# One 512-column product for the high and low parts of V and of the second-layer weights, halves added on VectorE

**Profiler page.** The page is one execution under the profiler, slowest core; times in us unless marked ns, Lnnn a source line. Parts: engine busy times, 40 slices in busy tenths (PEclk is TensorE's granted clock), DMA queues, the critical chain, the costliest instruction groups (busy, mean ns, idle before and its releaser), DMA issues.

```text
span 1161.0 us, 21809 instructions
## 1 busy us (share of the span) xinstructions
PE 1110.4 (96%) x8062; PEld 1100.6 (95%) x8062; DVE 890.0 (77%) x2296; ACT 542.1 (47%) x1129; POOL 460.8 (40%) x795
## 2 busy tenths in 40 slices
PE   6689999999999999999999995699999999999998
PEld 6689999999999999999999995699999999999998
DVE  5857787777778877777777553488888888888885
ACT  3224333433443334343334332666666666666752
POOL 4324333343334443343333323344544454444541
PEclk9689999999999999999999996799999999999999
DMA  5000000000000000000000000503030312303000
GB/s 163 1 1 1 1 1 2 1 1 1 1 1 1 1 1 1 1 1 1 1 2 1 1 1 9 164 24 99 28 104 19 108 35 89 101 31 98 28 26 26
DMA packets 39146, 34.28 MB, mean 30 GB/s; under 512 B 12467, under 2 KB 34691, under 8 KB 39043
## 3 DMA queue, kind: packets, MB, share of 16 engines
q1 hardware_dynamic: 39043, 32.91, 9.1%
HBM read 23.88 MB, written 9.02 MB: 28 GB/s over the span
## 4 chain that ended last, share of the span: by engine, by line
PE 93%; DVE 2%; DMA 1%; SPq 1%; ACT 1%; issue 1%; POOL 0%; DVEq 0%; ACTq 0%
PE ps L1170 44%; PE ps L1239 20%; PE ps L1390 18%; PE ps L1109 9%; DMA posb<-in_L_tok_pos 1%; PE ps L1176 1%; PE ps L1177 1%; DMA b_sb<-in_L_ffn_b 0%; PE ps L1258 0%; DVE xn L788 0%; SPq L370 0%; SPq L365 0%; DVE w_lo L960 0%; POOL Z L475 0%; DVE vf L804 0%
## 5 line engine op out<-in xcount | busy, mean ns | idle before, releaser
L1239 PE MATMUL ps<-V_hi,PT_hi 128*128 128x256 f32 (+3 forms) x648 | 183.9, 284 | 0.0
L1239 PE MATMUL ps<-V_lo,PT_hi 128*128 128x256 f32 (+3 forms) x648 | 183.7, 284 | 0.0
L1239 PE MATMUL ps<-V_hi,PT_lo 128*128 128x256 f32 (+3 forms) x648 | 183.7, 283 | 0.0
L583 ACT ACTIVATE probs<-ps,smax 128x1101 f32<-128x1101 f32 (+1 forms) x72 | 85.0, 1180 | 191.5 <-DVE smax L840 191.5
L1390 PE MATMUL ps<-w_hi,h_hi 128*128 128x256 f32 (+1 forms) x576 | 165.9, 288 | 0.0
L1390 PE MATMUL ps<-w_lo,h_hi 128*128 128x256 f32 (+1 forms) x576 | 162.2, 282 | 0.0
L1390 PE MATMUL ps<-w_hi,h_lo 128*128 128x256 f32 (+1 forms) x576 | 161.9, 281 | 0.0
L677 ACT ACTIVATE gel<-ps,b_cur 128x384 f32<-128x384 f32 (+1 forms) x192 | 106.4, 554 | 99.9 <-PE ps L1170 85.1
L1170 PE MATMUL ps<-xT_hi,G_hi 128*128 128x368 f32 (+1 forms) x432 | 150.1, 347 | 1.3 <-DVE G_lo L825 1.3
L983 DVE TENSOR_TENSOR h_lo<-gel,h_hi 128x384 fp32r<-128x384 f32 (+1 forms) x192 | 119.3, 661 | 32.5 <-ACT h_hi L680 31.9
L1170 PE MATMUL ps<-xT_lo,G_hi 128*128 128x368 f32 (+1 forms) x432 | 143.7, 333 | 0.0
(11 more groups left out here) (177 smaller groups left out, 2877.5 us busy)
## 6 DMA issues: line engine op xcount, KB each, us to landing
w_raw<-in_L_ffn_W SPq DMA_DIRECT2D x32, 512.0 KB, 5.4
out<-yb SPq DMA_DIRECT2D x64, 128.0 KB, 1.7
b_raw<-in_L_ffn_b SPq DMA_DIRECT2D x16, 128.0 KB, 6.0
img<-in_x SPq DMA_DIRECT2D x2, 784.0 KB, 5.3
posb<-in_L_tok_pos SPq DMA_DIRECT2D x1, 1024.0 KB, 9.0
Z<-in_txt SPq DMA_DIRECT2D x1, 616.0 KB
out<-yb SPq DMA_DIRECT2D x8, 77.0 KB
wq_sb<-in_L_attn_Wq SPq DMA_DIRECT2D x1, 256.0 KB, 6.3
```

Source lines behind the costliest of these rows:

```text
L583: act.activation(probs[0:r, 0:S].rearrange("p (a b) -> p a b", b=SW), scores[0:r], ACT.Exp, bias=smax[0:r, j, 2:3], scale=SCALE, accum_out ...
L1239: m = pe.matmul(ps[0:r, OB, 0:D], PT[0:kr, kt, 0:r], v_at(V, b, kt, kr), start=(n == 0), stop=(n == 3 * NT - 1))
```

**Starting point.**

- time, median of 3 (lowest to highest): 1159.78 us (1158.37 to 1161.21)
- profiled execution, its own time: 1163.29 us
- its span in the profile: 1161.0 us
- TensorE matmuls (PE) busy: 1110.4 us, 96%, 8,062 instructions
- TensorE weight loads (PEld) busy: 1100.6 us, 95%
- VectorE (DVE) busy: 890.0 us, 77%
- ScalarE (ACT), GpSimd (POOL) busy: 542.1 us (47%), 460.8 us (40%)
- chain of waits: PE 93%, DVE 2%, all else 5%
- of it by line: L1170 44%, L1239 20%, L1390 18%, L1109 9%
- idle time of PE before L1239 and L1390: 0.0 us
- granted TensorE clock, mean: 0.973 of full
- stage 60 to 700 us: PE busy 636.71 us, DVE busy 487.41 us
- stage 730 to 1145 us: PE busy 408.34 us, DVE busy 343.69 us

**Reference program.**

```python
h = concatenate([patches(x) @ W.T + b + pos, txt], axis=1)        # 8 x 1101 x 256
s = layernorm(h)
q, k, v = s @ Wq.T + bq, s @ Wk.T + bk, s @ Wv.T + bv
mask = (q[:, :, 0] != 0) & (k[:, :, 0] != 0)                      # of the row
prob = where(mask, softmax(q @ k.T / 16), 0)
h = h + (prob @ v) @ Wo.T + bo
x = layernorm(h)
# the router takes the mean of x over an image's tokens: 2 of 8 experts for each image, weights w
y = sum(w[e] * (gelu(x @ W1[e] + b1[e]) @ W2[e] + b2[e]) for e in the 2 experts)
h = h + layernorm(y + x) * gamma + beta
```

**Modification.** V's high and low parts become the two halves of one buffer, and so do those of the second-layer weights. For a high left-hand part, one product reads both halves and fills a whole PSUM bank of 512 columns: high x high in one half, high x low in the other. The product of the low left-hand part goes to the half that belongs to high x high. At the last slice the order of the two is turned round, so that the last product covers the whole bank. VectorE adds the two halves to the residual in two passes, with a semaphore between them.

```diff
--- before.py
+++ after.py
@@ -103,8 +103,8 @@
         imp = sb("imp", [P, 2, SIDE, 2, PD], F32R, wl)
         img = sb("img", [P, 2, PATCH * IMG], F32, wl)
         wl.close()
-        V_hi = sb("V_hi", [P, 2 * NT, D], F32R, ph)
-        V_lo = sb("V_lo", [P, 2 * NT, D], F32R, ph)
+        V_all = sb("V_all", [P, 2, 2 * NT, D], F32R, ph)
+        V_hi, V_lo = V_all[:, 0], V_all[:, 1]
         PT_hi = sb("PT_hi", [P, NT, P], F32R, ph)
         PT_lo = sb("PT_lo", [P, NT, P], F32R, ph)
         G_hi = sb("G_hi", [P, DH, CW], F32R, ph)
@@ -140,8 +140,8 @@
         raw = ExitStack()
         w2_raw = sb("w2_raw", [P, 2 * TOPK, FQ, D], F32, raw)
         raw.close()
-        w2_lo = sb("w2_lo", [P, 2 * TOPK, FQ, D], F32R, ff)
-        w2_hi = sb("w2_hi", [P, 2 * TOPK, FQ, D], F32R, ff)
+        w2_all = sb("w2_all", [P, 2, 2 * TOPK, FQ, D], F32R, ff)
+        w2_lo, w2_hi = w2_all[:, 0], w2_all[:, 1]
         x2s = sb("x2s", [P, NC, TC, D], F32, ff)
         xf_hi = sb("xf_hi", [P, 2, DH, CW], F32R, ff)
         xf_lo = sb("xf_lo", [P, 2, DH, CW], F32R, ff)
@@ -231,7 +231,9 @@
         o_ready = sem("o_ready")
         rinv_done = sem("rinv_done")
         rs_done = sem("rs_done")
+        o_half = sem("o_half")
         o_done = sem("o_done")
+        y_half = sem("y_half")
         st2_done = sem("st2_done")
         mv2_done = sem("mv2_done")
         ve2_done = sem("ve2_done")
@@ -280,7 +282,7 @@
 
         def y_psum(j, r):
 
-            return ps[0:r, (5, 6, 5)[j], 0:D]
+            return ps[0:r, (5, 6, 5)[j], :].rearrange("p (e d) -> p e d", e=2)
 
         def batches(eng, body):
 
@@ -861,6 +863,9 @@
                 dve.wait_ge(zb_ready, t + 1)
                 dve.wait_ge(o_ready, t + 1)
                 dve.scalar_tensor_tensor(out=z_at(t, r), in0=ps[0:r, OB, 0:D], scalar=smax[0:r, j, 5:6],
+                                         in1=z_at(t, r), op0=ALU.mult, op1=ALU.add).then_inc(o_half, 1)
+                dve.wait_ge(o_half, t + 1)
+                dve.scalar_tensor_tensor(out=z_at(t, r), in0=ps[0:r, OB, D:2 * D], scalar=smax[0:r, j, 5:6],
                                          in1=z_at(t, r), op0=ALU.mult, op1=ALU.add).then_inc(o_done, 1)
                 dve.wait_ge(o_done, t + 1)
                 dve.bn_stats(st2[0:r, j, :], z_at(t, r)).then_inc(st2_done, 1)
@@ -989,7 +994,9 @@
                 dve.wait_ge(x2b_ready, t + 1)
                 dve.wait_ge(stored[j], 16 * (b * NC + c + 1))
                 dve.wait_ge(y_ready, t + 1)
-                dve.tensor_tensor(yb[0:r, j, :], y_psum(j, r), x2s[0:r, c, j, :], ALU.add).then_inc(y_done, 1)
+                dve.tensor_tensor(yb[0:r, j, :], y_psum(j, r)[:, 0], x2s[0:r, c, j, :], ALU.add).then_inc(y_half, 1)
+                dve.wait_ge(y_half, t + 1)
+                dve.tensor_tensor(yb[0:r, j, :], y_psum(j, r)[:, 1], yb[0:r, j, :], ALU.add).then_inc(y_done, 1)
                 dve.wait_ge(y_done, TC + t + 1)
                 dve.bn_stats(st3[0:r, j, :], yb[0:r, j, :]).then_inc(st3_done, 1)
                 wait_apart(dve, st3_done, t + 1)
@@ -1230,14 +1237,16 @@
                     pe.wait_ge(v_lo, NT * (b + 1))
                 if j == 1:
                     pe.wait_ge(o_done, t)
-                n = 3 * TC * us[0]
+                n = 2 * TC * us[0]
+                wide = ps[0:r, OB, :].rearrange("p (e d) -> p e d", e=2)
                 for u in us:
                     pe.wait_ge(t_lo, NC * t + u + 1)
                     for kt in range(u * TC, (u + 1) * TC):
                         kr = LASTR if kt == NT - 1 else P
-                        for PT, V in ((PT_hi, V_hi), (PT_hi, V_lo), (PT_lo, V_hi)):
-                            m = pe.matmul(ps[0:r, OB, 0:D], PT[0:kr, kt, 0:r], v_at(V, b, kt, kr),
-                                          start=(n == 0), stop=(n == 3 * NT - 1))
+                        pair = ((PT_hi, 2), (PT_lo, 1))
+                        for PT, e in pair[::-1] if kt == NT - 1 else pair:
+                            m = pe.matmul(wide[:, 0:e], PT[0:kr, kt, 0:r], V_all[0:kr, 0:e, (b % 2) * NT + kt, :],
+                                          start=(n == 0), stop=(n == 2 * NT - 1))
                             n += 1
                 if us[-1] == NC - 1:
                     m.then_inc(o_ready, 1)
@@ -1386,10 +1395,11 @@
                         pe.wait_ge(h_lod, 4 + n + f + 1)
                         if c == 0 and q == 0:
                             pe.wait_ge(w2_lod, TOPK * b + k + 1)
-                    for H, W in ((h_hi, w2_hi), (h_hi, w2_lo), (h_lo, w2_hi)):
-                        ins = pe.matmul(y_psum(j, r), H[:, slot(c, f), j * P:j * P + r],
-                                        w2_at(W, b, k)[:, q * D:(q + 1) * D],
-                                        start=(i == 0), stop=(i == 3 * NF - 1))
+                    pair = ((h_hi, 0), (h_lo, 1))
+                    for H, e in pair[::-1] if f == NF - 1 else pair:
+                        ins = pe.matmul(y_psum(j, r)[:, e:], H[:, slot(c, f), j * P:j * P + r],
+                                        w2_all[:, e:, (b % 2) * TOPK + k, q, :],
+                                        start=(i == 0), stop=(i == 2 * NF - 1))
                         i += 1
                 ins.then_inc(y_ready, 1)
```

**Predicted.** The prediction took TensorE to bound the kernel: 1159.8 us, less 13.5 us for the dropped matmuls, plus 1.7 us for new waits, gives 1148 us, with 1142 to 1156 us in 8 cases of 10.

**Effect.** The kernel now needs 0.85% more time.

| | before | after |
|---|---|---|
| time, median of 5 runs each (lowest to highest) | 1161.21 us (1158.37 to 1164.99) | 1171.00 us (1168.47 to 1173.28) |
| profiled execution, its own time | 1163.29 us | 1171.00 us |
| its span | 1161.0 us | 1169.2 us |
| VectorE busy | 890.0 us, 77% | 950.7 us, 81% |
| matmuls | 8,062 | 6,838 |

The ratio is 1.0085, 95% interval 1.0058 to 1.0112: the change makes the kernel slower by 0.85%, about 10 us.

The account below looks back on a forecast made before the run.

Parts of the forecast that it names:

- TensorE bounds the kernel, and only its triple of products counts as long as VectorE keeps up.: Whole kernel: TensorE, busy 96% of the span with 93% of the chain of waits, sets the end if VectorE keeps up.
- A matmul less saves its fixed part: Attention and second layer: 1,224 fewer matmuls save 8 us and 4 to 7 us, 12 to 15 us in all.
- VectorE at 83% of the new span has room.: Both stages: one more VectorE pass per tile adds 65 us to 890 us, nearly all beside TensorE.
- The banks are asked for late enough.: Attention's accumulator is asked for only after scores and queries, the second layer's bank two tiles later.
- I allow 1 to 2 us for new waits.: Ends of chunks: passes delay low halves of probabilities and hidden activations, slack a microsecond or two; 1 to 2 us allowed.
- The strongest way to the other side: Each of 48 chunks: some 0.6 us of VectorE work bare on TensorE, 29 us, giving 1180 us; chance of slower 0.05.

**Why the prediction was wrong.**

The main cause is VectorE's second residual pass in the expert stage, 424 ns a tile: it costs 18 us. With that pass alone taken out, and with it the high x low term of the output, the changed kernel takes 1153.0 us in place of 1171. With a pass of that length added to the kernel before, whose TensorE work stays as it was, that one takes 1174.3 us in place of 1162.2 (12 us there, as an image of its TensorE work is 52.1 us long and not 51.6). The saving of the shorter products, 8 to 9 us in both stages together, doesn't make up for it.

- **TensorE bounds the kernel, and only its triple of products counts as long as VectorE keeps up.** That was right for the kernel before; the condition is what failed in the expert stage. There the chain of waits left TensorE; over the whole span it lay on it for 93% and now does for 64%.
- **A matmul less saves its fixed part, 12 ns in attention and 7 to 12 ns in the second layer, 12 to 15 us in all.** The direction was right, the size too large. A triple got shorter by 7 ns in attention, where nine products took 1.075 us and six now take 1.053, and by 6 ns in the second layer (three tiles in 8.42 us in place of 8.57). That is 4.5 and 3.5 us. With the change in attention alone the kernel gained 5.2 us (3.5 to 7.0), and with both products wide and no second pass in the expert stage 7.8 us (5.2 to 10.3). The fixed part of a narrow product in attention was 13 ns before, as forecast, but the 512-column product has one of 20 ns: it keeps part of what the missing one gives up.
- **VectorE at 83% of the new span has room.** The share came out at 81%, but it is an average over two stages and over places within an image. In the expert stage an image (three chunks of three tiles) took 52.1 us before, VectorE busy for 44.85 of them, and at one place VectorE was nearly late. The second layer of the middle chunk needs the low parts of the hidden layer, which VectorE forms; the first of the four was ready 0.9 us before TensorE asked for it and the fourth 0.6 us.
- **The banks are asked for late enough.** Right: with the second layer's bank given back a pass earlier and VectorE kept as long, the time stayed at 1171.8 us. In the changed kernel TensorE waited for a bank once, 0.25 us at 805 us.
- **"I allow 1 to 2 us for new waits."** This is the step that failed: the waits cost 18 us. The allowance took the slack before the low halves for a microsecond or two and did not add up the passes in front of it. The slack was 0.6 us, once per image, on a ring of waits that runs through VectorE, ScalarE, GpSimd and the second layer and takes one image to close. Six of the image's nine second passes lie on that ring, 2.7 us, while TensorE's own work of an image got half a microsecond shorter. The ring becomes 54.2 us long where TensorE needs 51.6 us (the period without the pass). TensorE then waits 0.6 to 1.9 us at this place in each of seven images, and works the slices behind it at VectorE's pace of one low half in 0.47 us, in place of 0.35.
- **The strongest way to the other side** was that VectorE's pass lies bare on TensorE in all 48 chunks, 29 us. The engine was right and the place wrong: nothing is bare in attention, and in the expert stage it is once per image.

How much of it is the place, and how much VectorE's load? With the bias sum, two short passes and a wait for GpSimd, moved behind the next residual add, the changed kernel takes 1160.0 us: at least 11 of the 18 us are the place. The same move in the kernel before changes nothing (1161.8 against 1162.2 us). After the move VectorE sets the pace: it is busy for 93% of an image of 52.67 us. But of its 49.15 us, 1.0 us came with the move itself, as ten of its 24 passes for low parts, and no longer six, now run beside GpSimd's additions and take 1.05 us in place of 0.55. That is 7 us over seven images, so whether the other 7 us are the load of the added passes or the price of the move stays open.

**What to carry to other kernels.**

Before a pass is added to an engine off the critical path, find the one place in the loop where that engine's results come closest to being late, and measure the slack at the end of that engine's work, not at its start. Set against that slack all the added passes that lie between two visits to it, not one of them. Read the busy share of the stage and of one turn of the loop, not of the span. A rare piece of work put ahead of what another engine is waiting for (here a bias sum once per image) should go behind it, but moving it pays only once the wait is real.

**What the runs showed of the hardware.**

**The fixed part of a matmul.** In attention the wide and the narrow product together take 0.35 us from start to start, where 768 columns at 2.4 GHz, one column a cycle, are 0.32 us; the timeline of PE after:

```profile
601.10 0.39 PE L1248 MATMUL ps<-V_all,PT_hi 128*128 128x512 f32 x1
601.33 0.27 PE L1248 MATMUL ps<-V_all,PT_lo 128*128 128x256 f32 x1
601.44 0.40 PE L1248 MATMUL ps<-V_all,PT_hi 128*128 128x512 f32 x1
```

Averaged over 70 to 690 us, a product of 512 columns is 233.2 ns ahead of the next start and one of 256 columns 117.0 ns, which leaves 20 and 10 ns above their columns. In the kernel before each product of 256 columns took 119.3 ns, 13 ns above its columns. So a pair carries 30 ns where a triple carried 38. The Trainium skill, TensorE: Matmul & The Clock Gate, section Wait — 56ns, not 53.3ns?, gives a fixed 2.5 ns for back-to-back matmuls; this trace, in which every product has a weight load of its own, shows several times that, and the measurement decides.

**The clock.** After a wait the granted clock sometimes fell to half, 1.2 GHz, in the changed kernel. Windows of eight microseconds with a wait in each:

```profile
816.00:824.00 8.00, 6.28 (x27) 5.13 (x27) 5.99 (x11) 4.26 (x10) 3.10 (x5) 0.79 0.06 18
...
872.00:880.00 8.00, 7.04 (x40) 5.47 (x39) 6.69 (x16) 5.53 (x11) 1.56 (x2) 1.00 0.00 0
...
928.00:936.00 8.00, 7.78 (x36) 6.44 (x37) 6.73 (x16) 5.57 (x11) 1.60 (x2) 0.79 0.01 3
```

It fell after the three waits of 1.9 us and not after those of 1.1 us. But with narrow products and the extra pass it stayed at 1.00 after a wait of 1.7 us (928 to 936 us) and fell after one of 1.65 us near 1092 us, so the length of the wait alone does not decide it. The Trainium skill, TensorE: Matmul & The Clock Gate, section What's actually happening, says that the throttled state is the default and that activity releases the clock; the trace agrees in so far as the clock fell to half only behind such waits between 760 and 1140 us, in the changed kernel three times, and never in the kernel before. The falls cost little here: from the second image on, those with a fall took 54.4 to 54.7 us and those without 54.2, some 1.2 us in all. That VectorE set the pace and TensorE had time to spare is the likely reason, but no run shows it apart.

**Passes of VectorE beside GpSimd.** The same pass took 0.45 us at 128 rows and 3.95 us at 77 rows, the timeline of DVE after:

```profile
901.98 0.45 DVE L1009 SCALAR_TENSOR_TENSOR yb<-yb,mv,gamma_row 128x256 f32<-128x256 f32 x1
...
902.98 3.95 DVE L1009 SCALAR_TENSOR_TENSOR yb<-yb,mv,gamma_row 77x256 f32<-77x256 f32 x1
```

At that time GpSimd ran six additions on SBUF (903.13 to 907.52 us). The Trainium skill, SBUF — State Buffer, section SBUF: two separate sides, says that a VectorE instruction with two SBUF inputs and a GpSimd one that reads SBUF exclude each other from a shared pair of ports, each for its whole length. The trace agrees: the long pass ends at 906.93 us, 0.28 us after the end of the fifth addition, and the sixth took 0.91 us at 77 rows where the one before took 0.74 at 128. No run here took GpSimd's work away. The kernel before has seven such passes of 3.95 to 3.97 us too, one in each image but one, so they are no part of the change, but the pass lies on the ring. The passes for low halves, 1.05 us beside GpSimd's additions and 0.55 us else, show the same on a smaller scale.
